# Staging a block's weights as bf16: plain 1 MB loads in one queue with casts on two engines, in place of casting DMAs

### What is the reference?

```python
# x: [32, 2048, 1024] f32; wq, wk, wv, wo: [1024, 1024] f32
# w_gate, w_up: [3072, 1024] int32; w_down: [1024, 3072] int32
xn = (x - mean(x)) / sqrt(var(x) + 1e-5)                 # over the 1024 channels
q, k, v = (heads(xn @ w.T) for w in (wq, wk, wv))        # 16 heads of 64
s = einsum('bhid,bhjd->bhij', q, k) * D                  # D = gamma_h ** (i - j) where i >= j, else 0
y = einsum('bhij,bhjd->bhid', s, v)                      # retention
y = (y - mean(y)) * rsqrt(var(y) + 1e-5)                 # mean and var over time and head_dim, per head
attn = (merge(y) * gn_w + gn_b) @ wo.T
h = silu(xn @ (w_gate / 127).T) * (xn @ (w_up / 127).T)
return x + attn + h @ (w_down / 127).T
```

### What does the change do?

The twenty slabs of wgu, wd and wo are no longer cast by DMA. Each is taken as two 1 MB halves, 40 pieces in all. SyncE loads a piece into a free buffer (ring slots 6 and 7, and parts of xn, yt and x that are not in use at the time), GpSimd casts the even pieces and ScalarE the odd ones into two 0.5 MB output buffers, and SyncE stores them. The pieces are cast in units 3 to 15 of the first projection phase, two or three to a unit, and the last seven in the first feed-forward chunk. The bf16 copies of the q, k and v weights are no longer stored from the ring: casting DMAs on GpSimd's queue make them in the feed-forward chunks 1 to 3 of the first sequence. The third x chunk is loaded into yt ahead of the last three wa pieces, the fourth after the first three pieces. The start is reordered: the statistics of the first x chunk go tile by tile, and the first projection begins after two of its four tiles. The columns of the projection weights in the ring are laid out so that the wa casts write contiguously. Unused helper lines (statistics and scaling of the first chunk by tile) are left out below.

```diff
+        if s == 0:
+
+            out += [("raw", 0, 0), ("raw", 0, 1)]
...
+NPIECE = 40
+def piece_source(k):
+    j = k // 2
+    if j < 12:
+        return "wgu", "s_gu", j
+    if j in (15, 19):
+        return "wo", "s_wo", (j - 15) // 4
+    return "wd", "s_wd", j - 12 if j < 15 else j - 13
+def pieces_at(u):
+    return [k for k in range(NPIECE) if 3 + 2 * k // 5 == u]
...
-    out = [("ln", n) for n in range(NC4)]
+    out = [("ln", 0), ("ln", 1), ("ln", 3)]
...
-        piece_at = (0, 1, 2, 3, 4, 5, 1, 2, 3, 4, 5, 1)
+        piece_at = (0, 1, 2, 3, 4, 5, 1, 4, 5, 1, 4, 5)
...
+        slab_cast = [(cast_p if k % 2 == 0 else cast_a, 7 + k // 2) for k in range(NPIECE)]
+        slab_buf, slab_count, filled = [], [], [0] * 4
+        for k in range(NPIECE):
+            b = k % 3 if k < 30 else (3 if k % 2 == 0 else 2)
+            filled[b] += 16
+            slab_buf.append(b)
+            slab_count.append(filled[b])
+        def slab_raw(k):
+            b = slab_buf[k]
+            if b < 2:
+                t = ring[6 + b][:]
+            elif b == 3:
+                t = xall[:, 2048:4096]
+            elif k <= 14:
+                t = xn[:, 12288:16384]
+            elif k <= 20:
+                t = yt[:, 12288:16384]
+            else:
+                t = xall[:, 0:2048]
+            return t.bitcast(F32 if piece_source(k)[0] == "wo" else I32)
+        def slab_out(k):
+            return ha[:, 2048 * (k % 2):2048 * (k % 2 + 1)] if k < 32 else xtm_all[:]
+        def slab_free(e, k):
+            if k == 32:
+                e.wait_ge(x_pe, 8 * NC4)
+            if k >= 2:
+                e.wait_ge(piece_st[k % 2], 16 * (k // 2))
+            if k > 32:
+                e.wait_ge(piece_st[(k - 1) % 2], 16 * ((k - 1) // 2 + 1))
+        def x_of(n, mt):
+            if n == 2:
+                return yt[:, 8192 + 2048 * mt:8192 + 2048 * (mt + 1)].bitcast(F32), x2_in[mt], 16
+            return xt[mt], x_in[mt], 16 * (xjob[("ln", n)] + 1)
...
+            def wait_staged(j):
+                for half in range(2):
+                    e.wait_ge(piece_st[half], 16 * (j + 1))
...
-            def store_a(i):
-                hf, kind = divmod(i, 3)
-                for part in range(2):
-                    e.wait_ge(*cast_of[6 * hf + 3 * part + kind])
-                e.dma_start(out=dram["s_a"][i], in_=ring[i][:]).then_inc(a_st, 16)
+            def slab_load(k):
+                if k == 2:
+                    e.wait_ge(*cast_of[11])
+                if k == 17:
+                    e.wait_ge(aff, 12)
+                if k in (23, 30):
+                    e.wait_ge(aff, 16)
+                before = [i for i in range(k) if slab_buf[i] == slab_buf[k]]
+                if before:
+                    e.wait_ge(*slab_cast[before[-1]])
+                name, _, j = piece_source(k)
+                e.dma_start(out=slab_raw(k), in_=dram[name][j][:, 2048 * (k % 2):2048 * (k % 2 + 1)]
+                            ).then_inc(piece_in[slab_buf[k]], 16)
+
+            def slab_store(k):
+                _, name, j = piece_source(k)
+                e.wait_ge(*slab_cast[k])
+                e.dma_start(out=dram[name][j][:, 2048 * (k % 2):2048 * (k % 2 + 1)],
+                            in_=slab_out(k)).then_inc(piece_st[k % 2], 16)
...
+            def load_x2(mt):
+                e.wait_ge(*cast_of[2 + mt // 2])
+                e.dma_start(out=x_of(2, mt)[0], in_=dram["x"][2, mt]).then_inc(x2_in[mt], 16)
+
+            load_x(("ln", 0), 0)
+            load_x(("ln", 0), 1)
             const("mhalf")
             const("ident")
             raw(0)
+            load_x(("ln", 0), 2)
+            load_x(("ln", 0), 3)
             raw(1)
...
-            for j in range(6, 12):
+            for j in range(6, 9):
+                raw(j)
+            for mt in range(4):
+                load_x2(mt)
+            for j in range(9, 12):
                 raw(j)
             for nm in ("bd64", "gnw", "gnb"):
                 const(nm)
-            for i in range(3):
-                store_a(i)
+            for k in range(3):
+                slab_load(k)
             for mt in range(4):
-                load_x(("ln", 2), mt)
-            for i in range(3, 6):
-                store_a(i)
-            for i in range(6, len(loads)):
-                kind, a, b = loads[i - R] if i >= R else ("", 0, 0)
+                load_x(("ln", 3), mt)
+            for k in range(NPIECE):
+                slab_store(k)
+                if k + 3 < 30:
+                    slab_load(k + 3)
+                elif 28 <= k < NPIECE - 2:
+                    slab_load(k + 2)
+                if k == 30:
+                    for i in range(8, 11):
+                        ring_load(i)
+                elif k == 33:
+                    for i in range(11, 16):
+                        ring_load(i)
+            for mt in range(4):
+                load_x(("res", 0), mt)
+            for i in range(16, len(loads)):
+                kind, a, b = loads[i - R]
...
-
-            def stage(src, dst, i, s):
-                e.dma_start(out=dram[dst][i].rearrange("p (a n) -> (p a) n", a=4),
-                            in_=dram[src][i].rearrange("p (a n) -> (p a) n", a=4)).then_inc(s[i], 16)
+                e.tensor_copy(piece_to(j), piece(j)).then_inc(cast_p, 1)
+
+            def slab(k):
+                slab_free(e, k)
+                e.wait_ge(piece_in[slab_buf[k]], slab_count[k])
+                e.tensor_copy(slab_out(k), slab_raw(k)).then_inc(cast_p, 1)
+
+            def stage_a(i):
+
+                hf, kind = divmod(i, 3)
+                for part in range(2):
+                    e.dma_start(
+                        out=dram["s_a"][i][:, 2048 * part:2048 * (part + 1)].rearrange("p (a n) -> p a n", a=2),
+                        in_=dram["wa"][6 * hf + 3 * part + kind].rearrange("p (a n) -> p a n", a=2)
+                    ).then_inc(staged_a[i], 16)
...
-                    if s == 0 and u >= 2:
-
-                        while 14 * staged < 20 * (u - 1):
-                            if staged < 12:
-                                stage("wgu", "s_gu", staged, staged_gu)
-                            elif staged < 18:
-                                stage("wd", "s_wd", staged - 12, staged_wd)
-                            else:
-                                stage("wo", "s_wo", staged - 18, staged_wo)
-                            staged += 1
...
+                    mine = [k for k in pieces_at(u) if k % 2 == 0] if s == 0 else []
+                    for k in mine[:1]:
+                        slab(k)
                     if u > 0:
                         state(s, 2 * u - 1)
+                    for k in mine[1:]:
+                        slab(k)
...
+                if s == 0:
+                    for u in range(NU, NU + 4):
+                        for k in pieces_at(u):
+                            if k % 2 == 0:
+                                slab(k)
...
+                    if s == 0 and f > 0:
+                        stage_a(2 * f - 2)
+                        stage_a(2 * f - 1)
...
+                    mine = [k for k in pieces_at(u) if k % 2 == 1] if s == 0 else []
+                    for k in mine[:1]:
+                        slab(k)
...
+                        if s == 0 and i == 0 and fm in (1, 4, 7, 10):
+                            slab(33 + 2 * (fm // 3))
...
+            state_zero()
+            ln_first(0)
+            ln_first(1)
+            ln_first(2)
+            evac_x_first(0)
+            evac_x_first(1)
+            ln_first(3)
+            for i in range(2, 8):
+                evac_x_first(i)
...
-                        o = 512 * kc + 256 * (g % 2)
+                        o = 2048 * (g % 2) + 256 * kc
...
-            for i in range(8):
-                if i > 1:
-                    e.wait_ge(x0_ev, i - 1)
-                transposes(0, i, 3 + i % 2)
-            e.wait_ge(x0_ev, 8)
+            for i in range(4):
+                transposes(0, i, 3 + i % 4)
+            e.wait_ge(x0_ev, 4)
...
+                    if ug == 0:
+                        for i in range(4, 8):
+                            transposes(0, i, 3 + i % 4)
+                        e.wait_ge(x0_ev, 8)
```

More of the change, by code:

```diff
@@ L115, in build_nc @@
         ring = [S(f"ring{i}", [128, 4096], BF16) for i in range(R)]
-        xt = [S(f"xt{i}", [128, 1024], F32) for i in range(4)]
-        xtm = [S(f"xtm{i}", [128, 1024], BF16) for i in range(2)]
+        xall = S("xall", [128, 4096], F32)
+        xt = [xall[:, 1024 * i:1024 * (i + 1)] for i in range(4)]
+        xtm_all = S("xtm", [128, 2048], BF16)
+        xtm = [xtm_all[:, 1024 * i:1024 * (i + 1)] for i in range(2)]
         cst = {nm: S(nm, shp, dt) for nm, shp, dt in CONSTS}
@@ L151, in build_nc @@
         raw_in = [sem(f"raw_in{i}") for i in range(12)]
-        a_st = sem("a_st")
+        x2_in = [sem(f"x2_in{i}") for i in range(4)]
+        piece_in = [sem(f"piece_in{i}") for i in range(4)]
```

(130 more changed lines are left out.)

15 lines of the change are left out of this document (7 added, 8 removed).

### What did one profiled run look like?

How to read it: one execution, slowest core, us unless ns; L and a number is a source line. 1 busy time by engine, 2 the same in 40 slices (tenths; PEclk the granted TensorE clock), 3 DMA queues, 4 the chain that set the end, 5 groups by cost and what they waited for, 6 DMA issues and landing times.

```text
span 3197.2 us, 47272 instructions; the slowest of 8 cores (3164.8 to 3197.2 us)
## 1 busy us (share of the span) xinstructions
PE 3075.5 (96%) x17672; PEld 1545.1 (48%) x17672; DVE 1021.4 (32%) x1972; ACT 424.7 (13%) x703; POOL 432.2 (14%) x562
## 2 busy tenths in 40 slices
PE   6769999999989999999999999999999999999998
PEld 4446444444456544444446644444445664444443
DVE  4446212212167512121227641212214762111120
ACT  2222101001011111010101110101001111011010
POOL 3122300000012130000002230100001223000000
PEclk9889999999999999999999999999999999999999
DMA  9988657656532446675741254757563234646461
GB/s 262 182 132 115 202 181 216 209 192 213 178 82 62 133 156 203 194 220 188 229 157 36 51 174 158 238 184 216 205 196 108 54 95 169 200 157 203 152 207 57
DMA packets 184874, 524.93 MB, mean 164 GB/s; under 512 B 112848, under 2 KB 113488, under 8 KB 138448
## 3 DMA queue, kind: packets, MB, share of 16 engines
q1 hardware_dynamic: 174480, 467.37, 46.5%
q0 software_dynamic: 10176, 54.53, 8.8%
HBM read 477.81 MB, written 60.82 MB: 168 GB/s over the span
## 4 chain that ended last, share of the span: by engine, by line
PE 92%; DMA 4%; another core or an unknown queue 1%; DVE 1%; issue 1%; POOL 0%; SPq 0%; DVEq 0%; ACT 0%; POOLq 0%; ACTq 0%
PE pb L943 41%; PE pb L990 28%; PE pb L764 13%; PE pb L755 6%; DMA sb_yt<-wa 2%; PE pb L813 1%; PE pb L829 1%; DMA out<-sb_xt 1%; DMA sb_ha<-sb_ha 1%; PE pb L786 1%; PE pb L802 1%; DMA sb_xt<-x 0%; DVE sb_ut L607 0%; PE pb L744 0%
## 5 line engine op out<-in xcount | busy, mean ns | idle before, releaser
L943 PE MATMUL pb<-sb_xn,sb_ring 128*128 128x512 bf16 x6144 | 1331.3, 379 | 0.0
L943 PEld LDWEIGHTS pb<-sb_xn,sb_ring 128*128 128x128 bf16 x6144 | 600.3, 98 | 722.3
L990 PE MATMUL pb<-sb_ring,sb_ha 128*128 128x512 bf16 x3072 | 668.3, 379 | 0.0
L668 DVE SCALAR_TENSOR_TENSOR sb_ha<-pb,sb_silu 128x512 bf16<-128x512 f32 x384 | 265.7, 692 | 971.4 <-PE pb L943 971.4
L764 PE MATMUL pb<-sb_xn,sb_ring 128*128 128x512 bf16 x2048 | 476.1, 385 | 0.0
L990 PEld LDWEIGHTS pb<-sb_ring,sb_ha 128*128 128x128 bf16 x3072 | 300.6, 98 | 362.5
L530 ACT ACTIVATE sb_silu<-pb 128x512 bf16<-128x512 f32 x384 | 229.4, 597 | 1750.9 <-PE pb L943 1750.9
L696 DVE TENSOR_TENSOR sb_xt<-pb,sb_xt 128x512 f32<-128x512 f32 x128 | 79.5, 684 | 821.4 <-PE pb L990 821.4
L764 PEld LDWEIGHTS pb<-sb_xn,sb_ring 128*128 128x128 bf16 x2048 | 191.9, 99 | 229.2 <-issue 13.2
L755 PE MATMUL pb<-sb_ring,sb_xn 128*128 128x256 bf16 x2048 | 240.8, 276 | 5.3 <-DVE sb_ha L577 2.8
L465 POOL DMA_DIRECT2D out<-sb_xt x64 | 35.0, 547 | 1461.4 <-DVE sb_xt L696 1459.3
(11 more groups left out here) (59 smaller groups left out, 971.0 us busy)
## 6 DMA issues: line engine op xcount, KB each, us to landing
sb_ring<-s_gu SPq DMA_DIRECT2D x192, 1024.0 KB, 6.5
sb_ring<-s_wd SPq DMA_DIRECT2D x96, 1024.0 KB, 5.9
sb_xt<-x SPq DMA_DIRECT2D x128, 512.0 KB, 9.1
sb_ring<-s_wo SPq DMA_DIRECT2D x32, 1024.0 KB, 5.7
out<-sb_xt POOLq DMA_DIRECT2D x64, 512.0 KB, 10.6
sb_ring<-s_a SPq DMA_DIRECT2D x18, 1024.0 KB, 4.9
s_gu<-wgu POOLq DMA_DIRECT2D x12, 1024.0 KB, 17.6
sb_yt<-wa SPq DMA_DIRECT2D x8, 1024.0 KB, 20.0
```

The lines of the kernel that those rows point to most:

```text
L668: e.scalar_tensor_tensor(ha[:, 512 * fm:512 * (fm + 1)], pb[4 * (i % 2) + (2 * fm + 1) % 3][:], INV127 * INV127, silu[fm % 2][:], ALU.mult ...
L943: m = e.matmul(pb[base + tile % 3][:], wt[:, o:o + 128], xn_at(i, kc), start=kc == 0, stop=kc == 7)
L990: m = e.matmul(pb[bank + mt][:], lhs, wt[:, 512 * k8:512 * (k8 + 1)], start=kc == 0, stop=kc == 31)
```

### How long did it take before?

| quantity | before |
|---|---|
| time, median of 3 runs | 3195.49 us (3191.61 to 3196.27) |
| time of the profiled execution | 3198.78 us |
| its span on the slowest core (core 5) | 3197.2 us |
| spans of the eight cores | 3164.8 to 3197.2 us |
| TensorE busy | 3075.5 us, 96% of the span |
| VectorE / ScalarE / GpSimd busy | 1021.4 / 424.7 / 432.2 us |
| DMA queue q1 (hardware) | 467.37 MB, 46.5% of 16 engines |
| DMA queue q0 (software: GpSimd's own) | 54.53 MB, 8.8% |

### Faster or slower?

New time over old: 1.0124, so slower.

The changed kernel takes 3233.12 us (median of 4 runs, 3225.33 to 3244.37) against 3195.49 us before (median of 3 runs). The ratio over these runs is 1.0124, with a 95% interval of 1.0077 to 1.017. It is slower, and outside the range of the prediction. Some runs of most kernels here are slower by some per cent, with a lower granted clock on one die or both, and are left out of every ratio. Its profiled execution took 3239.84 us, and the span of its slowest core, core 5 again, is 3238.3 us.

What follows compares the result with a forecast made beforehand. TensorE was taken to bound the kernel (96% of the span) except in the first projection phase; ending that near 247 us, plus 15 to 20 us charged, gave about 265 us, 53 us earlier, hence 3143 us (range 3125 to 3172).

Steps and rivals of the forecast that it cites:

- The later casting DMAs run in chunks with deep weight prefetch, and I charge nothing for them.: Feed-forward chunks: casting DMAs of the q, k, v copies run there with deep weight prefetch, charged nothing.
- The phase ends near 265 us, 53 us earlier.: First projection phase: end near 247 us plus 15 to 20 us charged for added staging, against 317.9 us before.
- The wa piece that starts unit 3: First projection phase: this piece, landing at 81.9 us before, should land near 65 us, behind some 19 MB at 319 GB/s.
- The 13 units of 13.3 us and the 8 us for transposes: First projection phase from unit 3 on: these would end it near 247 us, before the charge for added staging.
- Once the staging traffic had eased: First projection phase before the change: TensorE then ran 59.05 of 60 us at clock 1.00, against 34.1 between 180 and 240 us.
- The way to the other side that was named: First projection phase: three load buffers, two store buffers, one queue; at 8 us a piece it ends at 339 us, time 3217 us.
- the 5.3 us that a unit allowed for a piece: First projection phase: time per piece at 2.5 pieces per 13.3 us unit, against 4.9 us of DMA at 319 GB/s.

### Why was the prediction wrong?

The forecast was 3143 us, 53 us faster; the kernel became 38 us slower (3233.12 against 3195.49 us). The main cause is work that the change moved out of the projection phase into the feed-forward chunks behind it, at places where an engine's program order makes TensorE wait for it. There are two such places, and each alone costs about what the shorter phase gains: with the casting DMAs of the q, k and v copies issued after a chunk's x is normalized, the ratio to the kernel before fell from 1.0124 to 1.0004; with the last eight pieces left out instead, to 1.0009; with both, one run took 3169.5 us. By stages, core 5 (the slowest in both profiles) gains 29.7 us in the phase and loses 23.7 us in chunk 0 and 49.2 us in chunks 1 to 3; about 23 of the 49.2 us belong to a stretch of low clock that only cores 4 and 5 had (last point).

- **"The later casting DMAs run in chunks with deep weight prefetch, and I charge nothing for them."** This is the step that failed most. The weights were indeed loaded ahead, but the x of the next sequence was not: its tiles are asked for in the chunk in which they are normalized, and beside the casting DMAs a tile took 26.6 us to land (median of the four tiles in chunk 1, core 5) instead of 10.7. VectorE, waiting for x in its program order, kept the gate products from being evicted, and TensorE waited 16.1 to 22.6 us for it, depending on the core. Chunks 1 to 3 took 414.4 us on every core before and 437.1 us or more after; with the copies issued behind the scaling of x they took 414.4 us again on every core. Adding the same twelve DMAs to the kernel before took these chunks to 439.9 to 447.4 us and made it 1.37% slower (0.66% to 2.08%), part of that by a lower clock near its end. The Trainium skill, in "DMA: Bandwidth & Descriptors", section "Queues, rings and completion order", says that each DMA engine goes round between the queues that have work for it, packet by packet. The trace agrees as far as it goes: a load in SyncE's queue slowed while GpSimd's queue was busy, and with the copies issued 44 us after x was asked for, not 11 us before, the same four tiles took 9.9 us (core 4).
- **The tail of the staging, seven pieces behind the phase, was not in the sum at all.** Together with the last piece of the phase these are eight pieces through one output buffer. A 0.5 MB store took 21.0 us, ScalarE could not cast the next piece for 20.0 us, and the gate evictions behind that cast held TensorE up for 15.6 us; with waits on weight loads and a clock that fell meanwhile, chunk 0 took 165.4 us on core 5 (159.6 to 170.0 on the eight cores) instead of 141.7. With the eight pieces left out it took 142.8 to 144.2.
- **"The phase ends near 265 us, 53 us earlier."** The way was right and the size was off: it ended at 288.2 us, 29.7 us earlier. The wa piece that starts unit 3 landed at 63.6 us, as forecast (65). But 32.7 of the 51.3 us of waits for normalized x stayed, although VectorE's own waits for x loads in this stretch fell from 43.4 to 6.0 us: statistics, scaling on GpSimd and transposes follow one another where a chunk begins, with up to 10.7 us of idle TensorE each time, even when x has long landed (VectorE waited for no x load after 66 us). The 13 units of 13.3 us and the 8 us for transposes leave this out. The first gate weights, behind a piece's load in the one queue, cost 7.9 us more.
- **"Once the staging traffic had eased" TensorE was full.** The prediction read this from the kernel before, and it is a misreading: between 240 and 300 us, where TensorE ran 59.05 of 60 us, the DMA engines' share was 0.87, and GpSimd issued six casting DMAs there; between 180 and 240 us, where it ran 34.09, the share was 0.78 and they were three. What the slow stretch had, and the other had not, was a wait of 24.8 us for normalized x.
- **The way to the other side that was named was a closed loop of load, cast and store that takes 8 us a piece and not 4.9, and so makes the phase longer.** It was real, but in the other place. In the phase a unit took its two or three pieces and TensorE was 89% busy (53.34 of 60 us). In chunk 0, where one output buffer was left, casts of successive pieces came from 284.9 to 352.9 us, 68 us for seven steps, or 9.7 us a piece. The steps were unequal: two stores that stood behind three and five weight loads of 1 MB made steps of 16.1 and 23.1 us, and the last four took 5.3 to 5.9 us each.
- **The granted clock** made each wait dearer than its idle time. While TensorE stood still for 15.6 us the clock fell to a mean of 0.55 (320 to 330 us); it was 0.60 over the next 10 us, and 1.00 from 340 us on. Another stretch is not tied to a standstill: on cores 4 and 5 the clock was 0.81, neither of the two levels of 1.2 and 2.4 GHz, from 794 to 930 us, with TensorE busy almost throughout, while the other six cores stood at 1.00 (800 to 900 us). Up to the end of chunk 3, at 917 us, that is 123 us; at 1.00 the same work would have taken 0.81 x 123 = 100 us. Those 23 us are most of what parts core 5's 463.6 us from the 437.1 to 439.1 us of the other six cores. What brought the 0.81 is not shown. The change is slower without it too: two runs in which no core's mean clock lay under 0.982 took 3225.3 and 3226.4 us.

What stays open is whether it is the single output buffer or the amount of traffic that makes the eight pieces so slow. Issuing the five weight loads of chunk 0 one by one, with all of the work kept and the copies late, split the wait but left the series of eight casts at 68.6 us, chunk 0 at 170 us and the ratio at 0.999 (0.9975 to 1.0004). The traces speak for the traffic: in the changed kernel 19.51 MB moved between 285 and 353 us, and at 319 GB/s, the rate of the kernel before from 20 to 40 us, that would take an estimated 61 of the 68 us. No run gave the eight pieces a second output buffer. Nor did a run take the parts of the change apart that shorten the projection phase: the staging in another queue, the new order of the start and the new layout came together.

### What carries over to other kernels?

A stage that gets shorter because work moved out of it is only half of the sum: follow each moved transfer to its new place, and ask which load there has no prefetch, and which engine stands between that load and TensorE in program order. Here x had no prefetch and VectorE evicted between its statistics. Moving the transfer again, beside loads that TensorE does not wait for, took the loss away although it slowed those loads. A cast that waits for a store does not belong in front of evictions on the same engine, and before a wait in the trace is counted as a gain, it should be split into the part that the transfer causes and the part that a chain of small steps would cost anyway.

### What did the runs show of the hardware?

Casting 128x2048 int32 to bf16 took GpSimd 1.89 us and ScalarE 1.91 us, the same as from f32, so the casts themselves were short beside the 5.3 us that a unit allowed for a piece. A casting DMA of 0.5 MB of output took 30.7 us to land (median of four, chunk 1) beside x loads that took 26.6 us, and 18.7 us when issued behind them; the x loads that then stood beside it took 15.7 us, against 8.4 us in the kernel before. And a granted clock of 0.81, neither of the two levels, held on cores 4 and 5 from 794 to 930 us while TensorE's windows were full (50.00 of 50 us on core 5 from 850 us on). The Trainium skill, "TensorE: Matmul & The Clock Gate", section "Seeing it yourself", tells of a current limit that takes a whole die to 13/16 of the clock (0.81). The value agrees, "the whole die" does not: cores 6 and 7 of the same die were at 1.00 from 800 to 900 us, and all eight cores ran most of this kernel at 1.00. What took the two cores to 0.81 is not shown.
